# First attention: paired half matmuls begin only at fixed steps of a chunk, square sums at the steps between

### Which function is being tuned?

```python
q = _split_heads(x @ wq_w + wq_b)        # x: 2048 x 1024 per core
k = _split_heads(x @ wk_w + wk_b)
v = _split_heads(x @ wv_w + wv_b)
q, k = _rope(q, k)
scale = HEAD_DIM ** (-0.5)               # HEAD_DIM = 64
logits = jnp.einsum('bhqd,bhkd->bhqk', q, k) * scale
attn = jax.nn.softmax(logits, axis=-1)
y = jnp.einsum('bhqk,bhkd->bhqd', attn, v)
return y.transpose(0, 2, 1, 3).reshape(B, T, D) @ wo_w + wo_b
```

### Which lines change?

In the chunks 4 to 28 (head pairs 1 to 6 and the first chunk of pair 7) a "two" may begin only at the steps in `STARTS`, and a "one" only at those in `SINGLES`. `SLOTS` has other numbers; the old ones are kept as `FIRST` for head pair 0, and the first chunk of pair 7, which had 4 matmuls a step, follows `SLOTS`. In the planner's model a bank comes free 0.3 us earlier.

```diff
-SLOTS = (3, 2, 4, 4, 1, 1, 3, 3, 2, 3, 3, 2, 3, 3, 2, 3)
+SLOTS = (1, 1, 4, 4, 1, 1, 1, 3, 3, 3, 1, 1, 3, 3, 3, 1)
+STARTS = (2, 7, 8, 12, 13)
+FIRST = (3, 2, 4, 4, 1, 1, 3, 3, 2, 3, 3, 2, 3, 3, 2, 3)
+SINGLES = (0, 4, 5, 6, 10, 11, 15)
...
-    def choose(self, now, paced):
+    def choose(self, now, paced, place):
...
-            if i is not None and self.free(self.queue[i][1], now):
+            if i is not None and (place is None or place in (SINGLES if kinds == "sX" else STARTS)) and self.free(self.queue[i][1], now):
                 return ("one" if kinds == "sX" else "two", i)
-        if self.half is not None and not held and not any(job[0] in "KQVWU" and ready <= now + 3 for ready, job in self.queue):
+        if self.half is not None and not held and (place is None or place in STARTS) and not any(job[0] in "KQVWU" and ready <= now + 3 for ready, job in self.queue):
             return ("two", None)
...
-            self.bank_free[self.banks[g]] = self.dve - (0.75 if kind in "KQ" else 0) + 0.2
+            self.bank_free[self.banks[g]] = self.dve - (0.75 if kind in "KQ" else 0) - 0.1
...
+        place = self.units[qk][1] if paced and 4 <= self.units[qk][0] <= 28 else None
         while mm > 0:
             if self.open is None:
-                what = self.choose(now, paced)
+                what = self.choose(now, paced, place)
...
-                self.step(4, qk=u)
+                self.step(SLOTS[kt] if j == 0 else 4, qk=u)
...
-            self.step(SLOTS[kt], qk=u)
+            self.step((SLOTS if p > 0 else FIRST)[kt], qk=u)
```

### Where does the old version spend its time?

One profiled execution on the slowest core, in us unless ns is written; L12 is line 12 of the kernel. 1 busy time (PEld: TensorE's weight loads), 2 busy tenths in 40 slices (PEclk: granted clock), 3 DMA queues, 4 the chain that ended last, 5 costly groups with the idle time before them and its releaser, 6 DMA issues.

```text
span 2241.7 us, 38022 instructions; the slowest of 8 cores (2231.2 to 2241.7 us)
## 1 busy us (share of the span) xinstructions
PE 2023.5 (90%) x12024; PEld 920.5 (41%) x12024; DVE 1106.9 (49%) x1719; ACT 1111.7 (50%) x1340; POOL 818.3 (37%) x670
## 2 busy tenths in 40 slices
PE   6989999999987678888999999998888899999998
PEld 3444444444443333333444444443333444444443
DVE  5666666666646767766322221115676632222465
ACT  2489989899974266774211221126777432212000
POOL 3458666766633664320210002226442011000443
PEclk9999999999999899999999999999999999999999
DMA  8200000511052441244552205323024465221343
GB/s 240 31 1 11 11 11 2 104 30 39 32 149 76 159 123 56 96 123 160 94 95 38 38 10 141 122 101 98 35 94 118 147 126 94 38 39 19 132 169 123
DMA packets 54252, 186.36 MB, mean 83 GB/s; under 512 B 6960, under 2 KB 7344, under 8 KB 51888
## 3 DMA queue, kind: packets, MB, share of 16 engines
q1 hardware_dynamic: 38944, 132.54, 16.9%
q0 software_dynamic: 15120, 51.39, 13.8%
HBM read 189.14 MB, written 46.14 MB: 105 GB/s over the span
## 4 chain that ended last, share of the span: by engine, by line
PE 73%; issue 7%; DVE 7%; ACT 6%; DMA 4%; POOL 1%; SPq 1%; DVEq 0%; ACTq 0%; POOLq 0%
PE PS L1453 25%; PE PS L1468 14%; PE PS L1311 6%; ACT ARENA L1758 4%; PE PS L1252 3%; PE PS L1413 3%; PE PS L1276 2%; PE PS L1409 2%; PE PS L1203 2%; PE PS L1202 2%; DMA spill_x<-ARENA 2%; PE PS L1289 2%; PE PS L1254 2%; PE PS L1278 1%; PE PS L1419 1%
## 5 line engine op out<-in xcount | busy, mean ns | idle before, releaser
L1453 PE MATMUL PS<-ARENA 128*128 128x512 bf16 x2688 | 586.3, 381 | 3.1 <-DVE ARENA L1559 3.1
L1758 ACT ACTIVATE ARENA<-PS,gbias 128x1024 bf16<-128x1024 f32 x512 | 541.2, 1114 | 72.6 <-PE PS L1203 68.9
L1453 PEld LDWEIGHTS PS<-ARENA 128*128 128x128 bf16 x2688 | 263.7, 98 | 321.3 <-issue 9.0
L1826 ACT ACTIVATE ARENA<-PS,b_s 128x512 f32<-128x512 f32 x168 | 115.2, 687 | 465.0 <-PE PS L1453 465.0
L1559 DVE SCALAR_TENSOR_TENSOR ARENA<-PS,b_s,ARENA 128x512 bf16<-128x512 f32 x168 | 126.1, 751 | 429.5 <-ACT ARENA L1826 429.2
L1468 PE MATMUL PS<-ARENA 128*128 128x512 bf16 x1408 | 309.9, 382 | 4.2 <-DVE ARENA L1553 4.2
L1202 PE MATMUL PS<-ARENA 64*128 64x512 bf16 x512 | 192.4, 376 | 39.7 <-ACT ARENA L1758 35.6
L1468 PEld LDWEIGHTS PS<-ARENA 128*128 128x128 bf16 x1408 | 137.9, 98 | 170.0 <-issue 9.7
L1311 PE MATMUL PS<-ARENA 64*128 64x512 bf16 x680 | 190.5, 376 | 5.3 <-DVE mx L1673 1.5
L1254 PE MATMUL PS<-ARENA 64*128 64x512 bf16 x512 | 195.2, 381 | 0.0
L1252 PE MATMUL PS<-ARENA 64*128 64x512 bf16 x512 | 193.0, 377 | 2.3 <-PE PS L1278 0.5
(11 more groups left out here) (142 smaller groups left out, 3142.3 us busy)
## 6 DMA issues: line engine op xcount, KB each, us to landing
ARENA<-spill_x SPq DMA_DIRECT2D x80, 512.0 KB, 4.1
spill_x<-ARENA SPq DMA_DIRECT2D x64, 512.0 KB, 2.6
ARENA<-l_w POOLq DMA_DIRECT2D x44, 512.0 KB, 5.5
ARENA<-x SPq DMA_DIRECT2D x32, 512.0 KB, 11.8
ARENA<-l_w POOLq DMA_DIRECT2D x44, 256.0 KB, 8.1
ARENA<-xpos SPq DMA_DIRECT2D x8, 1024.0 KB, 6.9
ARENA<-spill_x SPq DMA_DIRECT2D x32, 256.0 KB, 2.8
out<-ARENA SPq DMA_DIRECT2D x16, 512.0 KB, 2.6
```

The costliest lines, as they stand in the source:

```text
L1453: k = e.matmul(bank(2 * p + ag), m.W1[cc % 4][:, c * 256 + ag * 128:c * 256 + ag * 128 + 128], m.XW[b][:, c, :], start=c == 0, stop=c == 7)
L1758: e.activation(exps(u), bank(2 * (u % 2), 2), AF.Exp, bias=gbias[a % 2][:, b:b + 1], scale=GSCALE).then_inc(s.S_exp, 1)
```

### How fast was the old version?

| | before |
|---|---|
| median of 3 runs | 2246.29 us |
| profiled execution | 2243.24 us |
| span in its trace, slowest core (core 1) | 2241.7 us |
| spans of the 8 cores | 2231.2 to 2241.7 us |
| TensorE busy | 2023.5 us (90%) |
| ScalarE busy | 1111.7 us (50%) |
| VectorE busy | 1106.9 us (49%) |
| GpSimd busy | 818.3 us (37%) |
| exponential of the first attention, line 1758 | x512, first start 86.7 us, last start 703.7 us |

### Did it help?

The edit cost 1.4% of the run time.

The changed kernel is slower: 2278.16 us (median of 4 runs) against 2246.41 us, a ratio of 1.0139 with a 95% interval of 1.0125 to 1.0153, that is 28 to 34 us. The profiled execution has a span of 2274.8 us on its slowest core (core 4; before, 2241.7 us on core 1). One of the four runs was disturbed (2500.49 us) and is not in the ratio.

The account below looks back on a forecast made before the run. TensorE and ScalarE share the pace, neither saturated (64.4 and 62.9 of 69 us). Exponential waits, 34.2 us over 400, are about 39 over the 460 touched; a sixth to a fifth goes, 6 to 8 us: 2239 us, range 2227 to 2250.

Parts of the forecast that it names:

- nothing is added or removed: First attention's key-tile steps: the same work is emitted in another order; only where a pair begins moves.
- for both engines have slack: VectorE's evictions and GpSimd's rotations get a steadier rhythm, counted as nothing: busy 42 and 47 us of 69.
- Single jobs fill the steps between, so that TensorE can regain its lead: First attention: bursts of eight begin five steps apart, single jobs between; TensorE regains its lead, only part of waits goes.
- The gain of 6 to 8 us from even bursts: First attention: a sixth to a fifth of about 39 us of exponential waits over 460 us goes.
- five exponentials in 5.17 us: Trace before the change: 1.03 us each while no half matmuls stand between scores, against waits of 0.73 and 0.52 us.
- The other side as the prediction told it: Jobs queue, output projection overruns into last head pair, 4-matmul steps starve exponentials; 25 chunks at 0.3 us, 2254 us; slower 0.18.

### Why was the prediction wrong?

The prediction was 2239 us, 2227 to 2250, with 0.62 for faster; measured were 2278.16 us.

**The main cause** is one number of the diff that the prediction did not price: in the planner's model a bank comes free 0.3 us earlier. With that number put back and all the rest of the change kept, the kernel took 2249.85 us, 28 of the 31.8 us less; with that number alone in the kernel before it took 2283.08 us. The mechanism is a wait of TensorE for VectorE, which has to read a finished result out of its bank (the eviction) before TensorE may write there again: the model now lets a square sum (one matmul) begin in the step right behind a finished pair of jobs, and the next pair right behind a square sum, into the bank that VectorE is still reading; in head pairs 1 to 6 the plan has 24 and 12 such places and had none before. In one such step the last matmul ended at 269.40 us, the eviction at 270.31 us, and the square sum's weights were loaded at 270.53 us; the exponential behind it came 0.75 us late. Moving the square sums of head pairs 1 to 6 one step later, with the number left as it is, took 11.5 us off, and the steps where they had stood went from 1.86 and 1.6 us to 1.0. Where that put one square sum right behind another, the wait came back there (1.62 to 2.41 us).

**The step that failed**: the change was taken for one of order alone, "nothing is added or removed: the same half matmuls, square sums, evictions and exponentials are emitted in another order", with VectorE's evictions counted as nothing, "for both engines have slack". The instructions are nearly the same, and VectorE has slack indeed (42 us busy in 69 before, 40 after). But the prediction asked how full the engine is and not how soon one eviction ends. A bank's turn from TensorE's last matmul over the eviction and back to TensorE took 1.1 us here (269.40 to 270.53), longer than a step of 1.0 us, and the scores behind the square sum waited with it. In 69 us TensorE was busy 60.7 us instead of 64.4.

**"Single jobs fill the steps between, so that TensorE can regain its lead"**: the places in the list of allowed steps are not harmless. Steps 4 and 10 stand right behind the bursts of steps 2 to 3 and 7 to 9, and a square sum in them cost 0.6 to 0.85 us each. With the number put back the planner itself moved them on to 5 and 11, and there they cost nothing.

**The gain of 6 to 8 us from even bursts**, a sixth to a fifth of the exponential's waits, which the prediction called an estimate without a row, had the right sign in the middle of the stage, and was mis-sized: without the number's part, head pairs 1 to 6 took 447.7 us against 449.8, so 2.1 us. The waits of the exponential from 220 to 620 us went from 34.2 to 32.5 us. The bursts were not what most of these waits hang on: steps 6 and 7 of a chunk take about 1.5 and 1.8 us with the fixed starts (1.84 and 1.63 before), step 6 even where it holds no half matmul at all. In these steps the plan catches up on value products that it held back while the chunk before was closed. This explains the size by the order of the work; it was not tried by itself. The prediction had read five exponentials in 5.17 us from 304.97 us on as a stretch with no half matmuls between the scores; the trace has three pairs of them there, from 308.93 to 309.76 us, and ScalarE waited only 0.16 us behind them.

**The other side as the prediction told it**, halves of the output projection that run over into the last head pair, did happen, though not as 0.3 us in every chunk. With the number put back it cost 4.8 us in head pair 7 of the slowest core, 91.7 to 96.6 us: a late job of the output projection held up SyncE's store and the loads of `x` behind it, GpSimd's additions of `x` started 4.25 us later, the product behind them that the final projection needs ended 4.7 us later, and one exponential waited 8.99 us instead of 2.31. VectorE's reciprocals, 1.7 us late by the same jobs, came second to that. Against the 2.1 us gained that leaves 2.7 us in the first attention; the whole kernel with the number put back is 1.0017 times the time before (1.0005 to 1.0029).

**The sum of the whole change**, by the time that the stage takes on the slowest core: head pair 0 gives +3.6 us, all of it the number's (with the number put back it takes 76.4 us); head pairs 1 to 6 +18.7 us, of which the number has +20.8 and the fixed starts -2.1; head pair 7 +11.3 us, of which the fixed starts have +4.8 and the number +6.4. Together 33.5 us, but for rounding. The last of the three is the least sure, as the eight cores of one trace differ by 3 to 4 us in it; by the medians of the cores (89.5 us before, 94.2 with the number put back, 104.0 with the whole change) the fixed starts have about 5 us and the number about 10 us there.

### What carries over to other kernels?

When the order of a kernel comes from a planner with modelled times, a constant of the model is part of the kernel: ask of each one which decision it flips, and change it apart from everything else. Before a job is moved closer to its forerunner, take from the timeline how long one turn of the shared bank takes, last matmul to eviction's end to next weight load, and compare it with the step; an engine's slack over the stage says nothing of that. And a rule that delays low-priority work must be followed to the place where that work ends up: here a job finished 3 us later held up a store, the loads behind it and GpSimd's work, a chain that had been just in time.

### What did the runs show of the hardware?

An idle time of TensorE in head pair 7 cost more than itself. Busy time per engine of the kernel with only the planner's number put back, around its wait of 8.99 us:

```profile
core 6: us, PE busy (x) PEld busy (x) DVE busy (x) ACT busy (x) POOL busy (x), PEclk, DMA share, GB/s
642.00:652.00 10.00, 2.79 (x14) 0.94 (x13) 1.58 (x2) 1.75 (x2) 7.01 (x6) 0.64 0.35 57
652.00:658.00 6.00, 6.00 (x26) 3.19 (x26) 0.00 (x0) 2.23 (x2) 0.00 (x0) 0.50 0.95 169
658.00:664.00 6.00, 6.00 (x52) 3.41 (x50) 1.61 (x3) 4.35 (x4) 0.00 (x0) 0.96 0.41 87
```

TensorE did 2.8 us of work in 10, and for the 6 us after that the granted clock was 0.50, the 1.2 GHz level: 26 matmuls in 6 us instead of 52 in the next 6. The exponentials there start 2.99 us apart. The Trainium skill, "TensorE: Matmul & The Clock Gate", section "What's actually happening", describes this: the throttled state is the default and activity releases it; this trace agrees. In head pairs 1 to 6 the waits of 0.7 us for a bank did not lower the clock: it is 1.00 in all windows of 69 us from 220 to 634 us, in the kernel before and in the changed one.
